# Attention with a gate: one factor pair per row of query and key weights, a constant exponential scale, and its bias as a third product row

## The diff under test

The factors of a pair's weights are now worked out for each row: the query row is multiplied by the square root of the ratio of the two rows' maxima and the key row by its inverse, so that their product is one. The bound over all rows (w_bound, w_prod) is gone, and the exponential has the constant scale 1/8 and no bias tile. The bias, the logarithm of the gain, is a third row of QB against the constant of KB, and is filled in at the start. The scale of V is applied to the weights of V (wv) and no longer to V (v1, v2). The tables of start times are new for all engines and all steps.

```diff
-TINY_ROW = 1.0e-15
+TINY_ROW = 1.0e-12
...
-QK_TOP = 2.0 ** 10
-MAX_UNIT = 2.0 ** 12
+MAX_UNIT = 2.0 ** 8
...
 AT = {
     "pe": {
-        "score": (-0.17, -0.17, 0.51, 1.58, 2.71, 3.58, 3.8, 5.39, 5.39, 9.2, 11.17, 12.37, 12.41, 13.23, 15.18,
-            15.63, 16.93, 17.68, 18.79, 18.98),
+        "score": (-0.56, 0.41, 1.1, 2.52, 2.72, 3.67, 6.1, 6.1, 8.91, 10.15, 12.52, 12.62, 12.73, 15.08, 15.13,
+            17.09, 17.16, 17.79, 18.14, 18.85),
...
@@ -238,12 +225,9 @@
 
         w_nat = sb("w_nat", [P, 2, 2, E + 1])
         w_max = sb("w_max", [P, 2])
-        w_prod = sb("w_prod", [P, 2, 2])
-        w_top = sb("w_top", [1, 1])
-        w_rec = sb("w_rec", [P, 3])
+        w_inverse = sb("w_inverse", [P, 1])
+        w_ratio = sb("w_ratio", [P, 1])
         w_scale = sb("w_scale", [P, 2])
-        score_scale = sb("score_scale", [P, HP])
-        ln_gain = sb("ln_gain", [P, 1])
         wT_hi = sb("wT_hi", [P, HP, 2, P], F32R)
         wT_lo = sb("wT_lo", [P, HP, 2, P], F32R)
         wvT_hi = sb("wvT_hi", [P, HP * P], F32R)
@@ -254,10 +238,10 @@
 
         QA = sb("QA", [P, 2, 2, S], F16)
         KA = sb("KA", [P, 2, 2, S], F16)
-        QB = sb("QB", [D + 2, 2, 2, S], F16)
+        QB = sb("QB", [D + 3, 2, 2, S], F16)
         QH, KH = sb("QH", [P, S], F16), sb("KH", [P, S], F16)
         QL, KL = sb("QL", [P, S], F16), sb("KL", [P, S], F16)
-        KB = sb("KB", [D + 2, 2, 2, S], F16)
+        KB = sb("KB", [D + 3, 2, 2, S], F16)
         V1 = sb("V1", [P, 2, T, 2 * QUAD, D + 1], F16)
         V2 = sb("V2", [P, 2, T, 2 * QUAD, D], F16)
         wv_all = sb("wv_all", [P, HP, E])
@@ -500,7 +482,9 @@
 
             pool.affine_select(out=causal[:, HALF - P:HALF], in_=causal[:, HALF - P:HALF], compare_op=ALU.is_ge,
                                fill=LOW, base=0, pattern=[[-1, P]], channel_multiplier=1).then_inc(s["causal_ready"], 1)
-            pool.memset(ln_gain[:, :], math.log(GAIN)).then_inc(s["gain_ready"], 1)
+            for column, power in enumerate((0.5, -0.5)):
+                pool.memset(powers[:, column:column + 1], power).then_inc(s["powers_ready"], 1)
+            pool.wait_ge(s["powers_ready"], 2)
             pool.memset(ones_row, 1.0).then_inc(s["ones_ready"], 1)
             for par in range(2):
                 pool.memset(V1[:, par, :, :, D:D + 1], SCALE).then_inc(s["fixed_ready"], 1)
@@ -516,22 +500,13 @@
                     wait(pool, p_hi_ready, u, n + 1)
                     inc(pool.tensor_tensor(out=p_lo[:, n % PART_SLOTS, P:P + cols], in0=probs[:, n % SLOTS, 0:cols],
                                            in1=p_hi[:, n % PART_SLOTS, P:P + cols], op=ALU.subtract), p_lo_ready)
-                elif kind == "w_prod":
+                elif kind == "w_scale":
+
 
                     wait(pool, w_max_ready, u, 1)
-                    pool.tensor_scalar(w_prod[:, u % 2, 0:1], w_max[:, 0:1], TINY_ROW, None, ALU.max).then_inc(s["w_step"], 1)
-                    pool.wait_ge(s["w_step"], u + 1)
-                    inc(pool.tensor_tensor(out=w_prod[:, u % 2, 1:2], in0=w_prod[:, u % 2, 0:1], in1=w_max[:, 1:2], op=ALU.mult), w_prod_ready)
-                elif kind == "w_scale":
-
-                    wait(pool, w_rec_ready, u, 2)
                     wait(pool, w_scaled, u, 0)
-                    pool.tensor_scalar(score_scale[:, u:u + 1], w_rec[:, 1:2], (E + 1) / (SCALE * QK_TOP), None, ALU.mult
-                                       ).then_inc(s["score_scaled"], 1)
-                    pool.tensor_scalar(w_scale[:, 0:1], w_rec[:, 0:1], QK_TOP / (E + 1), None, ALU.mult
-                                       ).then_inc(s["score_scaled"], 1)
-                    pool.wait_ge(s["score_scaled"], 2 * (u + 1))
-                    inc(pool.tensor_tensor(out=w_scale[:, 1:2], in0=w_prod[:, u % 2, 0:1], in1=w_rec[:, 2:3], op=ALU.mult), w_scale_ready)
+                    inc(pool.tensor_tensor(out=w_scale[:, :], in0=w_ratio[:, 0:1].to_broadcast([P, 2]), in1=powers[:, :],
+                                           op=ALU.pow), w_scale_ready)
                 elif kind == "g_low":
 
                     wait(pool, g_y_ready, u, 1)
@@ -585,14 +560,11 @@
             def item(kind, u, n):
                 turn, par = (kind, u, n), u % 2
                 if kind == "score":
-                    if u == 0 and n == 0:
-                        act.wait_ge(s["gain_ready"], 1)
                     wait(act, scores_ready, u, n + 1)
 
                     wait(act, p_lo_ready, u, n + 1 - SLOTS)
                     cols = P * sum(w for _, _, w in PIECES[n % NPC])
-                    inc(nc.scalar.activation(probs[:, n % SLOTS, 0:cols], score_ps[n % 2][:, 0:cols], ACT.Exp,
-                                             bias=ln_gain[:, 0:1], scale=score_scale[:, u % HP:u % HP + 1]), probs_ready)
+                    inc(nc.scalar.activation(probs[:, n % SLOTS, 0:cols], score_ps[n % 2][:, 0:cols], ACT.Exp, scale=1.0 / SCALE), probs_ready)
                 elif kind == "split":
 
                     if n % NPC in MASKED:
@@ -607,10 +579,7 @@
                 elif kind == "v1":
 
                     wait(act, turn_ready["v"], u, n + 1)
-                    if u == 0 and n == 0:
-                        act.wait_ge(s["v_scaled"], 1)
-                    inc(nc.scalar.activation(V1[:, par, n, :, 0:D], by_head(turn_bank(("v", u, n))[:, :]), ACT.Copy,
-                                             scale=v_scale[:, 0:1]), v1_ready)
+                    inc(nc.scalar.activation(V1[:, par, n, :, 0:D], by_head(turn_bank(("v", u, n))[:, :]), ACT.Copy), v1_ready)
                 elif kind == "qk":
 
                     which, half = WHICH[n], n % 2
@@ -649,8 +618,10 @@
                                                  scale=w_scale[:, i:i + 1]), w_scaled)
                 elif kind == "wv":
                     wait(act, turn_ready[kind], u, 1)
-                    inc(nc.scalar.activation(wvT_hi[:, u * HALF:(u + 1) * HALF], turn_bank(turn)[:, :], ACT.Copy),
-                        wv_hi_ready)
+                    if u == 0:
+                        act.wait_ge(s["v_scaled"], 1)
+                    inc(nc.scalar.activation(wvT_hi[:, u * HALF:(u + 1) * HALF], turn_bank(turn)[:, :], ACT.Copy,
+                                             scale=v_scale[:, 0:1]), wv_hi_ready)
                 elif kind == "xT":
 
                     wait(act, turn_ready[kind], u, n + 1)
@@ -669,7 +640,9 @@
         def _(dve):
             dve.sem_inc(count[gated][0], 1)
             for par in range(2):
-                nc.vector.memset(KB[D:D + 2, par, :, :], MAX_UNIT).then_inc(s["fixed_ready"], 1)
+                nc.vector.memset(KB[D:D + 3, par, :, :], MAX_UNIT).then_inc(s["fixed_ready"], 1)
+
+                nc.vector.memset(QB[D:D + 3, par, :, :], SCALE * math.log(GAIN) / MAX_UNIT).then_inc(s["fixed_ready"], 1)
             step = [0]
 
             def then(ins):
@@ -802,26 +775,15 @@
                 elif kind == "v2":
 
                     wait(dve, v1_ready, u, n + 1)
-                    inc(nc.vector.scalar_tensor_tensor(out=V2[:, par, n, :, :], in0=by_head(turn_bank(("v", u, n))[:, :]),
-                                                       scalar=v_scale[:, 0:1], in1=V1[:, par, n, :, 0:D], op0=ALU.mult,
-                                                       op1=ALU.subtract), v2_ready)
+                    inc(nc.vector.tensor_tensor(out=V2[:, par, n, :, :], in0=by_head(turn_bank(("v", u, n))[:, :]),
+                                                in1=V1[:, par, n, :, 0:D], op=ALU.subtract), v2_ready)
                 elif kind == "w_max":
                     dve.wait_ge(w_loaded[u % 2], (u // 2 + 1) * 64)
-                    wait(dve, w_prod_ready, u, 0)
-                    inc(nc.vector.tensor_reduce(w_max[:, :], w_nat[:, u % 2, :, :], AX.X, ALU.max, apply_absolute_value=True),
-                        w_max_ready)
-                elif kind == "w_bound" and n == 0:
-                    wait(dve, turn_ready[kind], u, 1)
-                    inc(nc.vector.reduce_max(w_top[:, :], turn_bank(turn)[0:1, 0:P], AX.X), w_bound_used)
-                    wait(dve, w_prod_ready, u, 1)
                     wait(dve, w_scale_ready, u, 0)
-                    inc(nc.vector.reciprocal(w_rec[:, 0:1], w_prod[:, u % 2, 0:1]), w_rec_ready)
-                elif kind == "w_bound":
-                    wait(dve, turn_ready[kind], u, 2)
-                    inc(nc.vector.tensor_scalar(w_rec[:, 1:2], turn_bank(turn)[:, 0:1], (E + 1) / QK_TOP, TINY,
-                                                ALU.mult, ALU.max), w_bound_used)
-                    wait(dve, w_bound_used, u, 2)
-                    inc(nc.vector.reciprocal(w_rec[:, 2:3], w_rec[:, 1:2]), w_rec_ready)
+                    then(nc.vector.tensor_reduce(w_max[:, :], w_nat[:, u % 2, :, :], AX.X, ALU.max, apply_absolute_value=True))
+                    then(nc.vector.tensor_scalar(w_max[:, :], w_max[:, :], TINY_ROW, None, ALU.max))
```

(97 more changed lines are left out.)

## The program it belongs to

```python
xn = layernorm(x)
q = einsum('bse,hde->bhsd', xn, Wq) + bq        # k and v in the same way
scores = where(causal, -inf, einsum('bhsd,bhtd->bhst', q, k) / 8)
att = softmax(scores) / 8
s = einsum('bhst,bhtd->bhsd', att, v).reshape(b, s, 16 * 64) @ proj
g = silu(xn @ int4(kernel) + bias + (xn @ a) @ b)
out = x + s * g
```

## Baseline

| what | value |
|---|---|
| median of 3 runs | 999.02 us |
| the profiled execution | 994.6 us |
| its span in the profile | 992.9 us |
| PE busy | 921.3 us (93%) |
| ACT busy | 904.9 us (91%) |
| POOL busy | 878.8 us (89%) |
| DVE busy | 726.1 us (73%) |

### Its profile

How to read it: one execution, slowest core, us unless ns; L and a number is a source line. 1 busy time by engine, 2 the same in 40 slices (tenths; PEclk the granted TensorE clock), 3 DMA queues, 4 the chain that set the end, 5 groups by cost and what they waited for, 6 DMA issues and landing times.

```text
span 992.9 us, 32073 instructions
## 1 busy us (share of the span) xinstructions
PE 921.3 (93%) x11578; PEld 652.6 (66%) x11578; DVE 726.1 (73%) x2173; ACT 904.9 (91%) x1683; POOL 878.8 (89%) x1236
## 2 busy tenths in 40 slices
PE   3799997999999998999999999899999999999996
PEld 2467665676667666667776666667776676766664
DVE  5888775877777785777787787587777777867661
ACT  1499997999999998999999999799999999999995
POOL 2089999999999999999999899999999999999996
PEclk9999999999999999999999999999999999999997
DMA  4322311222121322121222322122221212222200
GB/s 107 70 69 68 71 39 44 68 69 64 43 64 46 80 68 69 36 66 43 63 68 69 90 55 48 36 69 69 69 65 43 64 43 63 69 68 69 68 6 6
DMA packets 50941, 59.12 MB, mean 60 GB/s; under 512 B 13648, under 2 KB 26208, under 8 KB 50784
## 3 DMA queue, kind: packets, MB, share of 16 engines
q1 hardware_dynamic: 50784, 57.08, 24.6%
HBM read 4.36 MB, written 2.10 MB: 7 GB/s over the span
## 4 chain that ended last, share of the span: by engine, by line
PE 55%; ACT 13%; issue 10%; POOL 9%; DVE 6%; DMA 4%; SPq 3%; ACTq 0%; POOLq 0%; DVEq 0%
PE bank L965 14%; PE bank L934 9%; PE bank L989 8%; PE bank L935 8%; ACT probs L594 6%; POOL p_lo L517 5%; ACT p_hi L605 5%; PE bank L907 4%; PE bank L1024 3%; PE bank L909 3%; PE bank L908 3%; DMA QA<-QH 3%; PE bank L1018 2%; DVE bank L716 2%; SPq L433 2%
## 5 line engine op out<-in xcount | busy, mean ns | idle before, releaser
L517 POOL TENSOR_TENSOR p_lo<-probs,p_hi 128x512 f16<-128x512 f32 (+1 forms) x640 | 671.1, 1066 | 16.9 <-ACT p_hi L605 6.3
L594 ACT ACTIVATE probs<-bank,ln_gain,score_scale 128x512 f32<-128x512 f32 (+1 forms) x640 | 466.9, 753 | 24.8 <-PE bank L935 12.3
L605 ACT ACTIVATE p_hi<-probs 128x512 f16<-128x512 f32 (+1 forms) x640 | 365.9, 610 | 15.0 <-POOL probs L577 14.5
L965 PEld LDWEIGHTS bank<-V,p_hi 128*128 128x128 f16 x5120 | 279.5, 98 | 73.5 <-POOL p_lo L517 7.5
L965 PE MATMUL bank<-V,p_hi 128*128 128x65 f16 (+1 forms) x5120 | 297.1, 194 | 6.3 <-POOL p_lo L517 6.3
L965 PE MATMUL bank<-V,p_lo 128*128 128x65 f16 x2560 | 282.7, 194 | 0.0
L716 DVE CUSTOM_DVE_ANT_0 bank<-bank,causal 128x128 f32<-128x128 f32 (+3 forms) x512 | 248.4, 499 | 37.5 <-PE bank L989 25.6
L934 PE MATMUL bank<-QA,KA 128*128 128x512 f16 (+3 forms) x768 | 239.3, 329 | 24.9 <-ACT probs L594 19.5
L935 PE MATMUL bank<-QB,KB 66*128 66x512 f16 (+3 forms) x768 | 244.4, 328 | 0.0
L965 PEld LDWEIGHTS bank<-V,p_lo 128*128 128x128 f16 x2560 | 235.5, 98 | 0.0
L989 PE MATMUL bank<-KA,QA 128*128 128x512 f16 (+3 forms) x768 | 216.5, 330 | 11.4 <-DMA QA<-QH 9.3
(11 more groups left out here) (128 smaller groups left out, 1070.5 us busy)
## 6 DMA issues: line engine op xcount, KB each, us to landing
QA<-QH SPq DMA_DIRECT2D x128, 128.0 KB, 2.3
KA<-KH SPq DMA_DIRECT2D x64, 128.0 KB, 2.3
KB<-KH SPq DMA_DIRECT2D x64, 128.0 KB, 2.3
KA<-KL SPq DMA_DIRECT2D x64, 128.0 KB, 2.3
QB<-QL SPq DMA_DIRECT2D x64, 128.0 KB, 2.4
out_dram<-out_sb SPq DMA_DIRECT2D x32, 64.0 KB, 1.9
QB<-neg_max SPq DMA_DIRECT2D x126, 2.0 KB
x_sb<-in_L_attn_x_dram SPq DMA_DIRECT2D x3, 512.0 KB, 4.6
```

The costliest lines, as they stand in the source:

```text
L517: inc(pool.tensor_tensor(out=p_lo[:, n % PART_SLOTS, P:P + cols], in0=probs[:, n % SLOTS, 0:cols], in1=p_hi[:, n % PART_SLOTS, P:P + cols] ...
L594: inc(nc.scalar.activation(probs[:, n % SLOTS, 0:cols], score_ps[n % 2][:, 0:cols], ACT.Exp, bias=ln_gain[:, 0:1], scale=score_scale[:, u ...
L605: inc(nc.scalar.activation(p_hi[:, n % PART_SLOTS, P:P + cols], probs[:, n % SLOTS, 0:cols], ACT.Copy), p_hi_ready)
L965: last = mm(dst if v.shape[-1] == D + 1 else dst[:, 0:D], p, v, start=first, stop=x == len(products) - 1 and (j == i or j == i + 1), skip_ ...
```

## Expected

The prediction took PE as fullest in a steady stage with ACT and POOL nearly full. Winning perhaps half of PE's 37 idle us, 15 to 20 us, with the start as zero, gave 982 us, range 965 to 998.

## Measured

Change in run time: -2.8%.

The kernel after takes 972.83 us (median of 4 runs, 969.87 to 972.84), the kernel before 998.91 us beside it: a ratio of 0.9716, with a 95% interval of 0.9693 to 0.9738. That is 26.1 us less.

What follows compares the result with a forecast made beforehand.

Steps and rivals of the forecast that it cites:

- ACT was seen as a limit of the steady stage: In the steady stage PE, ACT and POOL are nearly full; PE's idle time mostly ends when the exponential on ACT finishes.
- The size of the saving: Exponential on ACT: 60 to 120 ns off each of 640, 40 to 75 us of ACT's 905.
- the caution that a constant bias operand might remain: Exponential on ACT: it may keep a constant bias operand, so 60 to 120 ns were expected off each.
- The copy to V: Copy to V on ACT: it loses its scale 64 times, saving another 5 us.
- The conversion into time: Steady part: the gain is the part of PE's 37 idle us that hung on ACT, perhaps half, 15 to 20 us.
- The redrawn orders as the way to a slower kernel: All engines: new orders fit real durations worse, 1% more PE idle time gives about 1008 us; chance of slower 0.12.
- The start as a zero: Start: two added QB fills and small steps against the dropped first weight bound, together zero within 3 us.
- The third product row costs PE nothing: Product on PE: 66 or 67 partitions, the same columns, so no added time.

## Review

### Why the prediction came out right, and where its sum did not

The main cause of the faster time is that the exponential on ACT lost its two per-partition operands, the scale tile and the bias tile. With either one given back to the kernel after, the pass over 512 columns took 688 ns, with both 780, with none 597: 91 to 92 ns for each operand. With this edit alone in the kernel before, 977.15 us were measured against 1001.51 beside it (ratio 0.9757); with the whole change, 972.83 against 998.91 (0.9716). So the operands bring 2.4 of the 2.8%.

Point by point:

- **ACT was seen as a limit of the steady stage, released by a shorter exponential.** Right. With both operands given back to the kernel after, it took 996.57 us against 1001.51, and ACT was again busy 238.45 of 250 us.
- **The size of the saving, 60 to 120 ns for each exponential, 40 to 75 us in all.** Too small. The step that failed was the caution that a constant bias operand might remain. The exponential before took 793 ns and the plain pass from PSUM of the same shape 604: the exponential fell to that floor, 597. ACT's busy time fell by 90.8 us with this edit alone (904.9 to 814.1) and by 98.2 with the whole change; that is less than the shortening of the single passes adds up to (196 ns over 512 columns), because neighbouring passes on ACT overlap in the trace. The Trainium skill, in "ScalarE: Activation LUTs", section "What ACT_TABLE_LOAD costs", says that each such pointer operand adds about 93 ns; the 91 ns measured here agree.
- **The copy to V, another 5 us.** It measured 762 ns before and 600 after, 10 us in 64 copies. Not all of it is the scale: with only the exponential's operands taken away, the copy kept its scale tile and was already at 699 ns.
- **The conversion into time: half of the 37 us that PE idles in the steady part, 15 to 20 us.** This term was too small and its reason failed; that it came near was luck. The operands alone brought 24.4 us (1001.51 to 977.15). The prediction took PE's busy time as fixed, so that only its idle time could be won. Between the first 60 and the last 43 us of the profiles PE was idle 37.2 us before and 36.0 after the whole change, while its busy time fell from 852.8 to 832.0 us. With the operands alone taken away it was idle 28.5 us and busy 842.2, for the same number of matmuls as before: 9 us of idle time won and 11 of busy time. So PE's busy share was no measure of its room. The Trainium skill, in "Perfetto Trace Analysis", section "Identifying the Most-Contended Engine", calls the share of matmul busy time a poor measure of how close a kernel is to its limit, since matmuls are pipelined; this trace agrees: the share is 93% before and after, though nearly the same matmuls are done in 2.8% less time. That the 11 us of busy time went because matmuls that are drawn 194 ns long start closer together is an inference from the view, and no run isolates it.
- **98 us off ACT, 26 us off the kernel.** The first half did nearly all. With one operand of the exponential left, ACT was busy 854.0 us and the kernel took 975.99 us (one run), 20.6 us less than with both (902.3 us of ACT); the second half, down to 806.7 us of ACT, gave about 3 us more, which one run does not set clear of the spread. From there neither PE nor POOL holds the kernel alone: with some 47 us taken from POOL it took 966.6 us (0.9667 of the kernel before), with some 50 us (an estimate) taken from PE 961.47 (0.9607). Whether the two limit it by turns or the fixed orders do stays open. So the doubt about the bias operand cost the forecast little.
- **The redrawn orders as the way to a slower kernel.** It did not happen. All the change but the two operands is worth 0.5% with the long exponential (0.9953, 0.9935 to 0.9972) and 0.4% with the short one (0.9757 to 0.9716), the latter hardly clear of the intervals. In the steady part the new orders show no gain: the exponentials span 914.2 us with them and 909.4 with the old ones, both with the short exponential.
- **The start as a zero, within 3 us.** Missed: it came 5 us earlier. The first exponential starts at 42.6 us instead of 47.6, although the fills of QB put the first statistics from 5.30 to 9.58 us. Every kernel with the new orders has it between 42.6 and 43.2, the one with the old orders and the short exponential at 49.0, so it is not the exponential that moved it. Before, PE did a tile of V at 23.20 us and the first key product at 24.65; after, it starts the key product at 19.56. Before, SP issued four loads of weights ahead of the first key copy, which it issued at 28.96 us; after, it issued it at 24.69. This matches the 0.4 to 0.5% above in size. The steps of the start were not run apart, nor was the V scale, so how that rest divides stays open.
- **The third product row costs PE nothing.** Right: 328 ns for a matmul of 66 partitions, 329 for 67.

### What to carry to other kernels

A per-partition scale or bias that is constant, or that can be folded into a row of the matmul ahead, is worth folding where ACT is within a few per cent of full: 91 ns off each pass for each operand here, some 75 ns of ACT's busy time. Expect the time to follow only until something else limits; here 48 us of ACT bought 21 us and the next 47 us bought about 3. And do not read PE's room from its busy share. The wait of its weight loads for the exponential is a better sign between kernels of the same orders (48.0 us with both operands, 34.3 with the scale tile, 27.5 with none, for 996.57, 975.99 and 972.83 us), but not across orders: with the old orders and the short exponential it was only 21.1 us, at 977.15.

### What the runs showed of the hardware that was not expected

A bias tile of zeros and a scale tile of 1/8 cost ACT about as much as real ones: 780 ns with both, 793 with the real ones in the kernel before. With constants the exponential takes 597 ns, no longer than a plain copy from PSUM (604).

A DVE step on almost no data can become long next to POOL's subtraction. The new step that bounds the maxima of two columns (L784) takes 168 ns at best and 3453 at worst. The timeline of the kernel after around the worst one, DVE:

```profile
167.13 3.45 DVE L784 TENSOR_SCALAR w_max<-w_max 128x2 f32<-128x2 f32 x1
170.62 0.16 DVE L785 RECIPROCAL w_inverse<-w_max 128x1 f32<-128x1 f32 x1
```

and POOL in the same microseconds:

```profile
166.97 0.40 POOL L552 TENSOR_SCALAR_AFFINE_SELECT probs<-probs 128x256 f32<-128x256 f32 x1
167.34 1.16 POOL L501 TENSOR_TENSOR p_lo<-probs,p_hi 128x512 f16<-128x512 f32 x1
168.45 0.29 POOL L552 TENSOR_SCALAR_AFFINE_SELECT probs<-probs 128x128 f32<-128x128 f32 x1
168.71 1.78 POOL L501 TENSOR_TENSOR p_lo<-probs,p_hi 128x384 f16<-128x384 f32 x2
170.44 0.29 POOL L552 TENSOR_SCALAR_AFFINE_SELECT probs<-probs 128x128 f32<-128x128 f32 x1
```

The DVE step starts while POOL is in a mask, and ends at 170.58 us, after POOL has gone through four more instructions (the 1.78 us are two), one straight behind the other. The Trainium skill, in "SBUF — State Buffer", section "Who interferes with whom", says that DVE in a 2-port mode and POOL shut each other out for a whole instruction; this trace agrees with it in kind and shows a wait longer than one. No run isolates the cause. The 8 steps take 5.9 us together, on an engine that is not the fullest.
